# The slice stage of a graph layer: its layer norm moved to ScalarE, its weights negated, its two extra tiles placed inside the row

**Trace summary.** How to read it: one execution, slowest core, us unless ns; L and a number is a source line. 1 busy time by engine, 2 the same in 40 slices (tenths; PEclk the granted TensorE clock), 3 DMA queues, 4 the chain that set the end, 5 groups by cost and what they waited for, 6 DMA issues and landing times. The chain is left out here.

```text
span 1886.3 us, 24320 instructions
## 1 busy us (share of the span) xinstructions
PE 1637.3 (87%) x5844; PEld 1000.7 (53%) x5844; DVE 1530.3 (81%) x4353; ACT 1268.2 (67%) x1824; POOL 1113.7 (59%) x980
## 2 busy tenths in 40 slices
PE   7997799999999999999999999955888798953998
PEld 6784355555555555555555555542333354532786
DVE  5663899999999999999999999967899989516122
ACT  2336998888898888898888898703767667621000
POOL 2333777777787877877777777835235484300620
PEclk9998999999999999999999999977999999966899
DMA  7576899999999999999899999615243131130576
GB/s 190 188 255 248 348 346 342 337 342 349 348 346 341 341 343 348 353 350 339 334 343 348 353 341 340 221 49 176 73 169 96 62 101 52 56 135 1 142 214 173
DMA packets 150089, 463.78 MB, mean 246 GB/s; under 512 B 33530, under 2 KB 103439, under 8 KB 141526
## 3 DMA queue, kind: packets, MB, share of 16 engines
q1 hardware_dynamic: 105730, 369.34, 51.8%
q0 software_dynamic: 33792, 83.86, 14.9%
q10 hardware_dynamic: 10448, 9.26, 1.5%
HBM read 428.84 MB, written 51.65 MB: 255 GB/s over the span
## 5 line engine op out<-in xcount | busy, mean ns | idle before, releaser
L752 POOL DMA_INDIRECT near<-node_table,column x576 | 726.6, 1261 | 220.4 <-issue 156.8
L723 ACT ACTIVATE seen<-adj 128x5120 bf16<-128x5120 f32 (+1 forms) x128 | 462.0, 3609 | 2.0
L718 ACT ACTIVATE seen<-adj 128x8192 bf16<-128x8192 f32 x64 | 450.0, 7031 | 15.8 <-PEq L333 9.8
L645 PE MATMUL p_f<-adj,fold_diag 128*128 128x512 f32 x768 | 391.5, 619 | 10.4 <-PEq L333 9.5
L645 PE MATMUL p_f<-half,fold_diag 128*128 128x512 f32 x640 | 300.0, 600 | 0.0
L665 PE MATMUL p_o<-near,ident 128*128 128x256 f32 x1280 | 294.0, 386 | 3.1 <-DVE near L567 3.1
L665 PEld LDWEIGHTS p_o<-near,ident 128*128 128x128 f32 x1280 | 248.3, 194 | 64.8 <-issue 32.9
L1330 ACT ACTIVATE ex<-logit,top 128x64 f32<-128x64 f32 x528 | 176.0, 337 | 47.4 <-DVE top L1257 47.3
L1496 POOL TENSOR_TENSOR slice_sum<-slice_sum,sw 128x512 f32<-128x512 f32 x65 | 84.2, 1295 | 192.0 <-DVE sw L1267 180.1
L567 DVE TENSOR_TENSOR near<-near,w 128x1280 f32<-128x1280 f32 x128 | 185.2, 1488 | 2.2
L645 PEld LDWEIGHTS p_f<-half,fold_diag 128*128 128x128 f32 x640 | 117.2, 191 | 124.0 <-issue 124.0
(11 more groups left out here) (316 smaller groups left out, 2622.2 us busy)
## 6 DMA issues: line engine op xcount, KB each, us to landing
adj<-in_adj SPq DMA_DIRECT2D x64, 4096.0 KB
slice_weights_t<-sw_t SPq DMA_DIRECT2D x66, 256.0 KB, 2.1
big<-slice_weights_t SPq DMA_DIRECT2D x66, 256.0 KB, 3.0
near<-node_table,column POOLq DMA_INDIRECT x576
node_table<-row_out SPq DMA_DIRECT2D x64, 132.0 KB, 3.5
resid<-residual_rows SPq DMA_DIRECT2D x64, 132.0 KB, 3.3
near<-node_table SPq DMA_DIRECT2D x64, 132.0 KB
x_rows<-resid SPq DMA_DIRECT2D x64, 128.0 KB, 2.6
```

The source lines that it names most:

```text
L645: mm = pe.matmul(p_f[u][:, side * SPAN:(side + 1) * SPAN], fold_diag[:, g * P:(g + 1) * P], src[:, block * SPAN:(block + 1) * SPAN], start ...
L718: nc.scalar.activation(seen[:], adj[:, u, :], ACT.Sign, accum_out=count[:, tile:tile + 1]).then_inc(counted, 1)
L723: nc.scalar.activation(seen[:, at], adj[:, tile % 2, at], ACT.Abs, accum_out=totals[:, part, tile:tile + 1]).then_inc(counted, 1)
L752: pool.indirect_dma_start(out=near[:, tile % NEARS * SLOTS + k, :], out_offset=None, in_=node_table, in_offset=bass.IndirectOffsetOnAxis(a ...
```

**Timings so far.**

| What | us |
|---|---|
| time before, median of 3 (lowest, highest) | 1890.05 (1887.13, 1892.64) |
| the profiled execution, its time | 1888.13 |
| its span in the profile | 1886.3 |
| VectorE busy, whole span | 1530.3 |
| ScalarE busy, whole span | 1268.2 |
| TensorE busy, whole span | 1637.3 |
| 1350 to 1400, in the slice stage: TensorE / VectorE / ScalarE / GpSimd busy | 42.12 / 48.25 / 36.83 / 14.08 |
| 1600 to 1640, late in the slice stage: the same | 40.00 / 25.78 / 23.95 / 13.25 |

**Reference program.**

```python
x = x + gnn(layernorm(x), adj)          # x 8192x256, adj 8192x8192, about 0.1% filled
x = x + ffn(layernorm(x))

def ffn(x):                             # H, P, G = 8, 64, 64
    fx = (x @ W_fx.T + b_fx)            # 8192x512, 8 heads of 64
    xm = (x @ W_x.T + b_x)
    sw = softmax((xm @ W_slice.T + b_slice) / max(temperature, 1e-6))   # per head, over 64 slices
    snorm = sw.sum(over the 8192 rows)
    st = einsum(fx, sw) / (snorm + 1e-5)    # 64 slice tokens
    ot = hydra(st)                          # a small sequence model over the 64 tokens
    out = einsum(ot, sw)
    return out @ out_w.T + out_b
```

**Patch.** ScalarE normalises: the rows go through one activation with a scale (1/std) and a bias (-mean/std, which VectorE computes once for eight tiles into `less`). The divisor is made negative when the weights are prepared, so that the logits come out negated (the negated bias belongs to the same preparation); their minimum is then the negated maximum, and the exponentials take them with scale -1. The statistics of the next eight tiles are taken three tiles ahead. The two exceptional groups are worked on 18 tiles apart instead of 17, their gathers three a tile instead of two, softmax and sums earlier, all scalings on GpSimd. The extra tiles take places 45 and 63 of a row of 66 instead of following behind, with statistics of their own, and the large weights of the next stage are asked for six places or so earlier. The path that redoes rows densely follows the negation too. The diff, cut to its core:

```diff
-X_FIRST = 6
-X_EACH = 17
+X_FIRST = 5
+X_EACH = 18
...
+                if self.negated:
+                    nc.vector.scalar_tensor_tensor(less[:, ds(q * TQ, TQ)], mean[:, ds(q * TQ, TQ)], -1.0, root_var[:, 1, :],
+                                                   ALU.mult, ALU.mult)
...
                 if j == TQ // 2 + 1:
+                    self.invert(dve, q)
+
+            def turn_early(self, dve, q, j):
+
+                if j <= TQ // 2:
+                    self.turn(dve, q, j)
+                if j == TQ // 2 + 2:
                     self.invert(dve, q)
 
...
-                    step(nc.vector.tensor_scalar(temp[:], temp[:], 1e-6, None, ALU.max))
+                    step(nc.vector.tensor_scalar(temp[:], temp[:], 1e-6, -1.0, ALU.max, ALU.mult))
...
+            X_FIND, X_LIST, X_PICK, X_SOFT, X_SCALE, X_ADD, X_STAT = 6, 12, 14, 22, 25, 32, 33
+            X_FLAG = X_FIRST + X_EACH * (EXC - 1) + X_LIST + 3
+            PLACES = NT + EXC
+            extra_at = [min(X_FIRST + X_EACH * e + X_STAT + 7, NT + e) for e in range(EXC)]
+            tile_at = list(range(NT))
+            for e in range(EXC):
+                tile_at.insert(extra_at[e], NT + e)
...
+                    def statistics(e, r):
+
+                        at = slice(NT + e, NT + e + 1)
+                        if r == X_STAT:
+                            stat_step.base, stat_step.n = 2 * e, 0
+                            dve.wait_ge(xadded, e + 1)
+                            stat_step(v.bn_stats(xstat6[:], x_sb[:, NT + e, :]))
+                            stat_step(v.bn_aggr(xmoments[:], xstat6[:]))
+                            v.tensor_copy(mean[:, at], xmoments[:, 0:1])
+                            v.tensor_scalar(xroot[:, 0:1], xmoments[:, 1:2], EPS, None, ALU.add).then_inc(xvar_done, 1)
+                        elif r == X_STAT + 2:
+                            dve.wait_ge(xroot_done, e + 1)
+                            v.reciprocal(rstd[:, at], xroot[:, 1:2]).then_inc(xinverted, 1)
+                            dve.wait_ge(xinverted, e + 1)
+                            v.scalar_tensor_tensor(less[:, at], mean[:, at], -1.0, rstd[:, at], ALU.mult, ALU.mult).then_inc(xnegated, 1)
...
                         step(v.tensor_tensor(logit[:, u, :], p_l[u][:], bc[:], ALU.add))
-                        step(v.tensor_reduce(top[:, u, MAX, :], by_head(logit[:, u, :]), AX.X, ALU.max))
-                        v.tensor_scalar(top[:, u, NEG_MAX, :], top[:, u, MAX, :], -1.0, None, ALU.mult).then_inc(shifted, 1)
-
-                    def weights(tile):
-
-                        u, step = tile % 2, weight_step
-                        step.base, step.n = tile, 0
-                        dve.wait_ge(ex_done, tile + 1)
+                        v.tensor_reduce(top[:, u, NEG_MAX, :], by_head(logit[:, u, :]), AX.X, ALU.min).then_inc(shifted, 1)
...
+                    EARLY = 3
+
+                    def look_ahead(i):
+                        q, j = divmod(i, TQ)
                         if q + 1 < XQ:
                             if j == 0:
                                 dve.wait_ge(x2_in, (q + 2) * 16)
-                            norm.turn(dve, q + 1, j)
-                        if tile + 3 < NT:
-                            normalise(tile + 3)
-                        extras(tile)
-                    weights(NT - 1)
-                    for tile in range(NT, X_END):
-                        extras(tile)
-                    dve.wait_ge(rows_in, 16)
-                    v.tensor_scalar(keep[:, NT:NT + EXC], rows_of[:], float(N), None, ALU.is_lt).then_inc(kept, 1)
-                    dve.wait_ge(kept, 1)
-                    dve.wait_ge(xadded, EXC)
-                    for e in range(EXC):
-                        norm.collect(dve, XQ, e)
-                    for e in range(EXC):
-                        norm.aggregate(dve, XQ, e)
-                    norm.add_eps(dve, XQ, EXC)
-                    norm.invert(dve, XQ)
-                    for e in range(EXC):
-                        normalise(NT + e)
-                    v.tensor_reduce(over_flag[:], over[:], AX.X, ALU.max).then_inc(flag_max, 1)
-                    for e in range(EXC):
-                        shift(NT + e)
-                        if e > 0:
-                            weights(NT + e - 1)
-                    weights(NT + EXC - 1)
-                    dve.wait_ge(flag_all, 1)
-                    v.tensor_scalar(over_int[:], over_flag[:], 0.0, None, ALU.is_gt).then_inc(flag_done, 1)
+                            norm.turn_early(dve, q + 1, j)
+                    for i in range(EARLY):
+                        look_ahead(i)
+                    for i in range(PLACES):
+                        shift(i)
+                        if i > 0:
+                            weights(i - 1)
+                        look_ahead(i + EARLY)
+                        extras(i)
+                    weights(PLACES - 1)
...
+                    def normalise(i):
+                        tile = tile_at[i]
+                        wait(act, t1_done, i - 7)
+                        if tile < NT:
+                            act.wait_ge(norm.rstd_done, tile // TQ + 1)
+                        else:
+                            act.wait_ge(xnegated, tile - NT + 1)
+                        nc.scalar.activation(xn[:, i % 8, :], x_sb[:, tile, :], ACT.Identity, bias=less[:, tile:tile + 1],
+                                             scale=rstd[:, tile:tile + 1]).then_inc(xn_done, 1)
...
+                                                       scale=-1.0, accum_out=top[:, u, SUM, h:h + 1])
...
+                    norm.root(act, 0)
+                    for i in range(4):
+                        normalise(i)
+                    for i in range(3):
+                        copy_rows(i)
+                    for i in range(PLACES):
+                        exponentials(i)
+                        if i > 0:
+                            copy_weights(i - 1)
+                        if i + 3 < PLACES:
+                            copy_rows(i + 3)
+                        if i % TQ == 2 and i // TQ + 1 < XQ:
+                            norm.root(act, i // TQ + 1)
+                        if i + 4 < PLACES:
+                            normalise(i + 4)
+                        extras(i)
+                    copy_weights(PLACES - 1)
...
-                            if 14 <= r < 14 + KX // 2:
-                                gather(e, range(2 * (r - 14), 2 * (r - 14) + 2))
-                            if X_SCALE <= r < X_SCALE + XG and not by_vector(e, r - X_SCALE):
+                            if X_PICK <= r < X_PICK + KX // 3:
+                                gather(e, range(3 * (r - X_PICK), 3 * (r - X_PICK) + 3))
+                            if X_SCALE <= r < X_SCALE + XG:
                                 pool.wait_ge(xnormed, e + 1)
-                                xscale(nc.gpsimd, r - X_SCALE).then_inc(xscaled_p, 1)
+                                xscale(nc.gpsimd, r - X_SCALE).then_inc(xscaled, 1)
...
+                    for i in range(PLACES):
+                        add(i)
+                        extras(i + 1)
+                        if i == X_FLAG + 1:
+                            pool.wait_ge(flag_max, 1)
+                            nc.gpsimd.partition_all_reduce(over_flag[:], over_flag[:], P, bass.bass_isa.ReduceOp.max).then_inc(flag_all, 1)
...
+                        if i == extra_at[EXC - 1] - 5:
+                            sp.wait_ge(xsummed, EXC * XG)
+                            for dst, src in loads_big:
+                                sp.dma_start(dst, src).then_inc(h_in, 16)
```

More of the change, by code:

```diff
@@ L190, in build, with __init__ @@
         rstd = sb("rstd", [P, NT + TQ])
+        less = sb("less", [P, NT + TQ])
         class Norm:
-            def __init__(self, name, x):
-                self.x = x
+            def __init__(self, name, x, negated=False):
+                self.x, self.negated = x, negated
                 self.gate, self.collected, self.aggregated = pace, sem(f"{name}_collected"), sem(f"{name}_aggregated")
@@ L1051, in build @@
             sw_t = sb("sw_t", [P, 2, S], c=c4)
-            top = sb("top", [P, 2, 4, H], c=c4)
-            MAX, NEG_MAX, SUM, INV_SUM = range(4)
+            top = sb("top", [P, 2, 3, H], c=c4)
+            NEG_MAX, SUM, INV_SUM = range(3)
             p_t = ps("b_p_t", [P, C], c4)
@@ L1059, in build @@
             p_1 = [ps(f"p_1{b}", [P, S], c4) for b in range(2)]
-            norm = Norm("second", x_sb)
+            norm = Norm("second", x_sb, True)
             x2_in = sem("x2_in")
@@ L1091, in build @@
             xstat = sb("xstat", [P, 3, H], c=c4)
+            xstat6, xmoments, xroot = sb("xstat6", [P, 6], c=c4), sb("xmoments", [P, 2], c=c4), sb("xroot", [P, 2], c=c4)
+            xstats, xvar_done, xroot_done = sem("xstats"), sem("xvar_done"), sem("xroot_done")
+            xinverted, xnegated = sem("xinverted"), sem("xnegated")
```

(192 more changed lines are left out.)

22 lines of the change are left out of this document (9 added, 13 removed).

**Outcome.** New time over old: 0.991, so faster.

| What | before | after |
|---|---|---|
| time, median (lowest to highest), us | 1888.59 (1885.8 to 1892.64) | 1872.48 (1871.02 to 1873.83) |
| ratio after to before, 95% interval | | 0.991 (0.9891 to 0.993) |
| span of the profiled execution, us | 1886.3 | 1869.2 |

What follows compares the result with a forecast made beforehand. The prediction took TensorE's floor, 4.9 us a tile, to bound the slice stage after the change. Savings of 20, 13 and 12 us less about 5 made 40 us, to 1850 us, 8 times in 10 between 1833 and 1868 us.

Steps and rivals of the forecast that it cites:

- VectorE sets the pace and the others wait for it while it works through the exceptional rows: Slice stage, about 1290 to 1670 us: VectorE carries the row; TensorE and ScalarE wait, TensorE 0.98 us before one matmul.
- Taking the normalisation and the negation away frees about 0.9 us a tile: VectorE, slice stage: loses normalisation, 0.77 us a tile, and negation, 0.41 on average; counted as 0.9 of 5.9 us.
- 20 us for 34 such tiles: Slice stage: some 34 tiles that also search the exceptional rows save 0.6 us each, 20 us.
- TensorE catches the saving at 4.9 us a tile, with ScalarE just under it at 4.4: Slice stage: TensorE's floor, 4.9 us a tile, and ScalarE's 4.4 us keep most of the 0.9 us from coming through.
- 26 later tiles save 0.5 us each, 13 us: Later slice-stage tiles, nearer TensorE's floor and freed of three scalings on VectorE: 0.5 us each, 13 us saved.
- The tail gives 12 us: End of slice stage: a 22.5 us serial chain for two extra tiles becomes two periods, 10 us, saving 12 us.
- Two more square roots cost about 5 us: ScalarE, slice stage: two more roots, each with a table load and a load back, cost about 5 us if on the path.
- The other side, ScalarE turns slowest and each tile gets longer: Slice stage: ScalarE becomes slowest, 0.2 us more a tile, tail saves little: about 1897 us; slower by over 0.3%, chance 0.04.

**Why the kernel gained 16 us and not 40.**

The row of the slice stage has 66 places after the change, one for each of the 64 tiles and of the two extra ones; VectorE searches the exceptional rows in places 6 to 33. The main cause of the net gain is the normalisation's move from VectorE to ScalarE, and it acts in the search. With the normalisation alone given back to VectorE the kernel took 1887.5 us, beside 1890.8 for the kernel before; the change took 1872.5, beside 1888.6. The main cause of the shortfall is that two other pieces of the change put new waits inside the row: with the flag's reduction on GpSimd moved behind the gathers the kernel took 1865.1 us, with the large weight loads spread out 1868.3 us, and with both 1856.1 us, inside the forecast's range. That is 16 of the 24 us that were missing. That it comes so near to 1850 is in part luck: the forecast booked 13 us in the later tiles for work taken from VectorE, and in no run did the normalisation's move show a saving there.

- **VectorE sets the pace and the others wait for it while it works through the exceptional rows: right in the search.** There VectorE was busy 140.8 of 150.0 us before, 5.55 us a tile. Late in the stage, from 1600 to 1640 us, it was TensorE, busy 40.00 of 40.00 us.
- **Taking the normalisation and the negation away frees about 0.9 us a tile: a little too high.** Places 6 to 33 went from 5.55 to 5.03 us, 0.52 a place, and the forecast of 0.6 for such tiles was close; with the normalisation back on VectorE they took 5.53 us again. One normalisation taken back cost 0.71 us in a place where nothing else differed. The forecast booked 20 us for 34 such tiles; these 27 places gave 14.2, and the other seven fall into the later stretch.
- **TensorE catches the saving at 4.9 us a tile, with ScalarE just under it at 4.4: wrong, both periods were too long.** In the search VectorE still sets the pace: it has no wait in a place of 4.81 us. Where VectorE has little else to do, in the light places, the starts from place 60 to 63 are 3.89, 3.89 and 4.11 us apart with a full normalisation on ScalarE, and VectorE waits 1.6 to 1.8 us for its exponentials in each. Over these 12 us TensorE was busy for 12.00 and ScalarE for 11.89, with TensorE's logit matmuls starting 4.1 us apart at a granted clock of 1.00. So TensorE needs about 4.1 us a tile and ScalarE about 3.9; the stretch is too short to tell which of them leads. The estimate for TensorE took a place's length, 5.87 us, less one wait of 0.98; it left out a second wait of 0.34 us, for the normalised rows, and that the clock granted from 1480 to 1500 us was 0.93.
- **26 later tiles save 0.5 us each, 13 us: this is the step that failed.** From tile 33 to tile 63 the kernel took 180.2 us for 32 places where it had taken 166.5 for 30 tiles. Less two places at 4.8 us, which the forecast booked with the tail, that is 4 us lost instead of 13 gained. The forecast counted what left this stretch and not what the change put into it. The reduction over partitions, 0.38 us busy but 13.8 us of GpSimd, came amid the second group's gathers, and VectorE waited 9.0 us for the last of them. Then 4.4 MB of loads, all asked for at once, stood ahead of the small stores that free ScalarE's buffers, and ScalarE waited 5.0 us. Both had stood behind tile 63 before. With both out of the way the same 32 places took 164.8 us, 5.15 a place against 5.55, so 0.40 of the 0.5 was there. It does not show as the normalisation's: with that alone given back to VectorE, and both waits still in, the 32 places took 180.6 us against 180.2. Which other piece gave it, or whether the waits hid the normalisation's share, no run shows.
- **The tail gives 12 us: near.** The last weights to the copy of the sums went from 22.5 to 3.3 us; less two places at 4.8 us that is 9.6 us.
- **Two more square roots cost about 5 us: the size fits, the count does not.** VectorE waited 5.4 us in all for the two roots of the extra tiles. But these tiles had shared one root in the tail before, so there is one root more and not two: ScalarE's table loads in the stage went from 17 to 19, at 1.28 us each. No run had the roots taken out.
- **The other side, ScalarE turns slowest and each tile gets longer: did not come.** ScalarE had no gap in the light places, and neither had TensorE, but they ran at 3.9 to 4.1 us.

What is still not accounted for by a run is how the remaining parts, negation, earlier statistics and places of the extra tiles, share the gain in the tail and in the later tiles. Together and with the two new waits they came to about 3 us; as the waits cost 16 us, that is an estimated 19 us without them.

**What to carry to other kernels.**

When work moves from the end of a stage into its row, price the engine time it holds, not its busy time, and look at what stands behind it in that engine's and that queue's order: two helpers for which no other engine is seen waiting in the tail of the kernel before took 16 of the 35 us that this change could have brought (1890.8 less 1856.1). Spread large loads over several steps when small stores that free buffers share their queue. And test a slow engine's period by finding a stretch in which no one else's work lies on it; a period less one wait is not a floor (here 4.9 us by that sum, and 4.1 in the light places).

**What the hardware showed beyond the forecast.**

**A reduction over partitions on GpSimd holds the engine for 13 to 14 us around 0.38 us of busy time.** In the changed kernel 5.83 us lie ahead and 7.58 us behind, with the reduction later 5.63 and 7.02; in both cases nothing in the profile was waited for. In the kernel before, where it stood in the tail, 5.69 us lay ahead of it, too. The Trainium skill (GPSIMD Engine Reference, Instruction dispatch) says that the first call of a freshly loaded kernel pays a load of code of about 6 us that no instruction in the profile shows. Both gaps are of this size, one on each side; no run here told whether code was loaded in either.

**A normalisation on VectorE takes 0.4 us alone and 0.77 us beside a sum on GpSimd.** In the kernel before, timelines of both engines at two places:

```profile
1365.44 1.26 POOL L1496 TENSOR_TENSOR slice_sum<-slice_sum,sw 128x512 f32<-128x512 f32 x1 [4.72 <-DVE sw L1267]
1365.62 1.12 DVE L231 COPY rstd<-root_var 128x8 f32<-128x8 f32 x1
1366.85 0.42 DVE L254 TENSOR_SCALAR b_xn<-x,mean,rstd 128x256 f32<-128x256 f32 x1
```

```profile
1485.06 1.27 POOL L1496 TENSOR_TENSOR slice_sum<-slice_sum,sw 128x512 f32<-128x512 f32 x1 [6.17 <-DVE sw L1267]
...
1485.71 0.77 DVE L254 TENSOR_SCALAR b_xn<-x,mean,rstd 128x256 f32<-128x256 f32 x1
```

In the second the normalisation begins while GpSimd adds, to 1486.33, and ends 0.15 us after it. In the first it begins after GpSimd's end, at 1366.70, and takes 0.42 us; there it is a copy of 8 columns that starts during the sum and lasts to 1366.74. So part of the 0.7 us that the move saved at such a place was, by these two places, waiting for GpSimd. The Trainium skill (SBUF — State Buffer, SBUF: two separate sides) says that VectorE in its two-port modes and GpSimd share a pair of ports as an exclusive lock, and that ScalarE has its own. These rows agree that a normalisation that starts during the sum takes longer; that it ends only 0.15 us after the sum, where alone it takes 0.42, they leave open, as the spans on GpSimd are rough. On ScalarE the same rows cost 0.606 us on average.

**A wait of some 10 us costs the clock too.** TensorE's granted clock was 0.66 over the 20 us with the gather's wait and 1.00 over the same stretch without it, and the logit matmuls behind the gap took 3.75 us, the four of them, against the usual 1.88. Shorter waits went with a lower clock in some places and not in others: after ScalarE's wait of 5.0 us, with TensorE busy for 1.92 us from 1630 to 1635, it was 0.50 from 1635 to 1640, the lower of its two levels (1.2 GHz), and behind a wait of 2.0 us near place 61 it was 0.60 for 4 us with the reduction near the end of the row and the loads spread, and 1.00 in the changed kernel.
